# Steps 3 to 6 of two eight-batch stages as a hardware loop over pairs instead of unrolled code

### Which function is being tuned?

```
x = x + attention(layernorm(x))        # per batch: q k^T, softmax over 512, v, projection
x = x + ffn(layernorm(x))              # rms, router: top 4 of 16 experts, then for each expert
                                       #   h = t w1^T + b1; s = swiglu(h); acc += route * (s w2^T + b2)
x = x + mamba2(layernorm(x))           # conv of 4 taps, state-space scan over 512 rows, gate, rms, projection
x = x + ffn(layernorm(x))
```

### Which lines change?

A new helper, `skew_pairs`, takes the place of `skewed` at all eight places (GpSimd, ScalarE, VectorE and TensorE, in the attention and the state-space stage). Steps -1, 0, 1, 2 and 7 are still written out. Steps 3 to 6 become a hardware loop of two passes; a pass holds two steps, so that the parity stays a constant. In the loop, i is a register, and with it the semaphore values and the addresses that depend on the batch. Python tests such as `isinstance(b, int)`, by which one-time work is put at certain batches, are false there; those batches lie outside the loop.

```
-        def skewed(eng, step, before={}):
-            for i in range(-1, NB):
+        def skew_pairs(eng, step, before={}):
+            for i in range(-1, 3):
                 if i in before:
                     before[i]()
-                step(i, i % 2, i < NB - 1, i >= 0, i >= 1, i >= 2)
+                step(i, i % 2, True, i >= 0, i >= 1, i >= 2)
+            with eng.Fori(3, NB - 2, 2) as i:
+                step(i, 1, True, True, True, True)
+                step(i + 1, 0, True, True, True, True)
+            step(NB - 1, (NB - 1) % 2, False, True, True, True)
...
-            skewed(eng, step)
+            skew_pairs(eng, step)
```

More of the change, by code:

```diff
@@ L476, in step @@
                     router_chain(R1, i - 1)
-            skewed(eng, step, before={1: lambda: (late_constants(), ssm_weights()), 2: b2_parts})
+            skew_pairs(eng, step, before={1: lambda: (late_constants(), ssm_weights()), 2: b2_parts})
             def after_first(R, F):
@@ L1420, in step @@
                     weigh(F2, 0, 0)
-            skewed(eng, step, before={0: lambda: add_sum(F1, NB - 1, 0)})
+            skew_pairs(eng, step, before={0: lambda: add_sum(F1, NB - 1, 0)})
             ffn_all(R2, F2)
@@ L1905, in step @@
                     router_parts(R2, i - 2, bank(5), lambda: wait(eng, M["gT"], least(NT * i + 3, NT * NB)))
-            skewed(eng, step, before={0: first_chunks})
+            skew_pairs(eng, step, before={0: first_chunks})
             ffn_all(R2, F2)
```

### What does the profiler show before the change?

How to read it: one execution, slowest core, us unless ns; L and a number is a source line. 1 busy time by engine, 2 the same in 40 slices (tenths; PEclk the granted TensorE clock), 3 DMA queues, 4 the chain that set the end, 5 groups by cost and what they waited for, 6 DMA issues and landing times. The chain is left out here.

```text
span 753.1 us, 13026 instructions
## 1 busy us (share of the span) xinstructions
PE 713.9 (95%) x3800; PEld 578.2 (77%) x3800; DVE 630.8 (84%) x1484; ACT 571.2 (76%) x1082; POOL 281.0 (37%) x417
## 2 busy tenths in 40 slices
PE   4999999999998999978999999999899999899997
PEld 2678788888786878757888888888778887687885
DVE  3568887999898899856779899899869989978986
ACT  2667677888987888847777787777678888778885
POOL 2336454102224113005677677667741210521020
PEclk9999999999999999999999999999999999999999
DMA  8000012654554545200000000000046456545651
GB/s 261 8 2 3 5 36 71 216 197 153 196 194 153 171 169 196 93 0 1 2 1 2 3 3 1 9 3 1 31 163 210 168 192 216 182 146 173 228 196 44
DMA packets 29236, 77.19 MB, mean 102 GB/s; under 512 B 4883, under 2 KB 9454, under 8 KB 29166
## 3 DMA queue, kind: packets, MB, share of 16 engines
q1 hardware_dynamic: 29012, 76.36, 30.1%
q10 hardware_dynamic: 154, 0.00, 0.0%
HBM read 73.73 MB, written 2.62 MB: 101 GB/s over the span
## 5 line engine op out<-in xcount | busy, mean ns | idle before, releaser
L687 ACT ACTIVATE s_ring<-ps,b1T 128x512 f32<-128x512 f32 x256 | 173.4, 690 | 53.5 <-PE ps L1581 51.8
L1107 DVE SCALAR_TENSOR_TENSOR s_ring<-s_ring,top_col,r_all 128x1024 f32<-128x1024 f32 x128 | 167.7, 1311 | 29.1 <-ACT s_ring L687 28.7
L1114 DVE TENSOR_TENSOR s_lo<-s_ring,s_hi 128x1024 fp32r<-128x1024 f32 x128 | 162.0, 1265 | 3.0 <-ACT s_hi L693 3.0
L693 ACT ACTIVATE s_hi<-s_ring 128x1024 fp32r<-128x1024 f32 x128 | 135.1, 1056 | 6.0 <-DVE s_ring L1107 5.7
L1555 PE MATMUL ps<-s_hi,w_hi 128*128 128x512 f32 x256 | 102.3, 400 | 3.6 <-DVE s_lo L1114 3.6
L1579 PE MATMUL ps<-ffn_hi,w_hi 128*128 128x512 f32 x256 | 104.2, 407 | 0.0
L1557 PE MATMUL ps<-s_hi,w_lo 128*128 128x512 f32 x256 | 101.8, 398 | 0.0
L1556 PE MATMUL ps<-s_lo,w_hi 128*128 128x512 f32 x256 | 101.7, 397 | 0.0
L1580 PE MATMUL ps<-ffn_lo,w_hi 128*128 128x512 f32 x256 | 101.4, 396 | 0.0
L1581 PE MATMUL ps<-ffn_hi,w_lo 128*128 128x512 f32 x256 | 101.3, 396 | 0.0
L453 POOL CAST rows_r<-rows_f 80x512 fp32r<-80x512 f32 x16 | 20.7, 1295 | 143.1 <-DMA rows_f<-route_dram 143.1
(11 more groups left out here) (230 smaller groups left out, 1568.2 us busy)
## 6 DMA issues: line engine op xcount, KB each, us to landing
r_all<-route_dram SPq DMA_DIRECT2D x128, 512.0 KB, 3.9
out_dram<-X SPq DMA_DIRECT2D x8, 256.0 KB, 4.5
X<-in_L_attn_a_x_dram SPq DMA_DIRECT2D x1, 1536.0 KB, 11.0
rows_f<-route_dram SPq DMA_DIRECT2D x48, 32.0 KB, 3.0
w_rows<-in_L_ffn_mlp_w_dram SPq DMA_DIRECT2D x1, 1024.0 KB, 7.4
route_dram<-route_cols SPq DMA_DIRECT2D x64, 8.0 KB, 1.5
X<-in_L_attn_a_x_dram SPq DMA_DIRECT2D x2, 256.0 KB, 3.6
in_rows<-in_L_attn_b_W_in_dram SPq DMA_DIRECT2D x1, 384.0 KB
```

Of the source, the lines that this page charges most:

```text
L687: eng.activation(s_ring[q % NR][:, e % 2, :], bank(e % 4), ACT.Silu, bias=b1T[:, e:e + 1], scale=ALPHA).then_inc(F["act"], 1)
L693: eng.activation(s_hi[q % NR][:, :, :], s_ring[q % NR][:, :, :], ACT.Copy).then_inc(F["hi"], 1)
L1107: eng.scalar_tensor_tensor(out=s_ring[q % NR][:, :, :], in0=s_ring[q % NR][:, :, :], scalar=top_col[:, 0:1], in1=r_all[q % NR][:, :, :], o ...
L1114: eng.tensor_tensor(s_lo[q % NR][:, :, :], s_ring[q % NR][:, :, :], s_hi[q % NR][:, :, :].bitcast(F32), ALU.subtract).then_inc(F["lo"], 1)
```

### What were the times without the change?

| | |
|---|---|
| median of three runs | 756.54 us (754.81 to 758.5) |
| profiled execution, its own time | 754.81 us |
| its span in the trace | 753.1 us |
| busy PE / PE weight load | 713.9 / 578.2 us |
| busy VectorE / ScalarE / GpSimd | 630.8 / 571.2 / 281.0 us |
| instructions in the trace | 13026 |

### What happened to the run time?

Slower: a run takes 1.1% more time than it did.

The changed kernel takes 764.6 us (median, 763.29 to 765.02) against 755.67 us for the kernel before on the same chip: ratio 1.0111, 95% interval 1.0077 to 1.0146, some 8.4 us slower. The profiled execution took 764.16 us, with a span of 762.4 us.

The account below looks back on a forecast made before the run. The prediction took TensorE to bound the kernel where the change acts, with VectorE close behind. It added 7 us of register work and 3 us of jumps to 756.5 us: about 767 us, range 754 to 790.

Parts of the forecast that it names:

- the direction: Whole kernel: slower by over 0.5%, chance 0.65; within 0.5% 0.23; faster by over 0.5% 0.12.
- the two terms: Both skewed stages: register work not hidden, 6 to 8 us, and jumps back, 2 to 4 us, added to 756.5 us.
- TensorE bounds the stage, and VectorE is next to it: Skewed stages: TensorE busy 25 of 25 us or nearly so; VectorE 21.6 to 23.0 in the state-space stage.
- The change removes nothing of weight: Whole kernel: no matmul, vector work or transfer goes away, so there is nothing to win beyond noise.
- The forecast's way to a gain: Sequencers hide arithmetic and jumps, a shorter program spares ScalarE's fetch waits before attn: about 753 us; faster by over 0.5%, 0.12.
- Instruction loading "is no load worth naming": DMA engines: 31 and 39 instruction packets take 0.3% and 0.1% of the span, so a shorter program wins little.
- Register work at 6 to 8 us: Loop steps: semaphore and address arithmetic not hidden, 1 to 1.5 us per state-space step, 0.5 us in the attention stage.
- Jumps at 2 to 4 us in all: One jump back per engine and stage; on whichever engine is tightest, 1 to 2 us each.

### Why the direction was right and the two terms were not

The forecast was slower, about 767 us, and 764.6 us was measured. Both terms that made the sum were wrong, in opposite directions: some 7 us of register work, of which 1 to 2 us were found, and some 3 us of jumps, of which one alone took 6.45 us. That their sum came close is luck.

**The main cause** is one jump of one engine. VectorE's loop in the state-space stage has 355 instructions in its body. At the jump back its code is no longer at hand and is loaded again, as the lengths of the bodies and the instruction packets below show. VectorE stands still for 2.8 us, and in the changed kernel for another 1.15 us before the thirteenth instruction. TensorE, which bounds this stage, waits 3.02 us and then works at half its clock for some 6 us. The step with the jump takes 33.77 us instead of 27.32 us. These 6.45 us stand against 9.3 us between the two profiled executions and 8.4 us between the medians. With that one loop written out and the other seven kept, the kernel took 757.66 us against 756.57 us for the kernel before; with that loop run once, so that nothing jumps back, 756.94 us.

**TensorE bounds the stage, and VectorE is next to it: right.** TensorE was busy for about 25 of 25 us, and a stop of VectorE left it dry about 3 us later, when the work in hand was done.

**The change removes nothing of weight: right.** Busy time stayed the same on VectorE (630.8 us), and the transfer engines did not get less to do that mattered. The forecast's way to a gain, that a shorter program spares ScalarE's waits of up to 2.0 us ahead of `attn`, did not come about. They were 7.9 us in four before, and in the changed kernel:

```profile
ACT attn L636 <- issue: 8.0, 4, 2.0
```

**Instruction loading "is no load worth naming": the step that failed as a guide to the cost.** The forecast read the share of the transfer engines' time that instruction packets took (0.3% and 0.1%) and was right about that share. What costs after a jump is how long one load takes while nothing else is at hand. That is 2.8 us at a time, with no weight in any share: the changed kernel's rows still say 0.2% and 0.2%.

**Register work at 6 to 8 us: far too large.** It was put at 1 to 1.5 us for each state-space step and 0.5 us for each attention step. Steps outside the jump took 27.49 and 27.43 us instead of 27.32 us, so 0.1 to 0.2 us each, and an attention step 0.25 us more. The register operations take 30 to 90 ns each on the sequencer, and little of that shows in the steps. The seven other loops with all of theirs cost 1.3 us when VectorE's long one was written out, with an interval that reaches zero.

**Jumps at 2 to 4 us in all, spread over the tightest engines: too small, and wrongly spread.** Behind seven of the eight jumps the loop's next record came within 0.3 us. The eighth cost 6.45 us by the marks on TensorE. The forecast asked which engine was tight and not how long its loop's body was. It took about 92 instructions of VectorE for a step, but the profile's row that this came from counts busy ones alone, over 25 us (79 and 93 in two stretches); with register operations and waits the body had 355 in two steps, some 178 in each step of 27.3 us. Made one step long, 190 instructions, the same loop jumped three times with about 0.5 us of idle time each and the kernel took 758.22 us. Made 357 instructions long by idle waits, the attention loop, whose jump had been free, paused for 2.8 us. The Trainium skill says in "Runtime: NRT & Kernel Launch", section "Instruction fetch mechanics", that a taken branch whose target isn't in the current window of pages forces a fetch before execution can continue. These runs agree: 0.2 to 0.3 us with 177, 190 and 236 instructions, 2.8 us with 355 and 357, and a packet of instructions in the trace ahead of each restart after 2.8 us.

**The clock: not in the forecast.** TensorE fell to 1.2 GHz within a stretch of 3.02 us without work; the granted clock was 0.93 over 482 to 483 us and 0.50 behind that. After 2.24 us without work, with that loop alone in the kernel, it did not fall, and the step with the jump was 2.9 us over instead of 6.45. Moved by 64 instructions, the changed kernel lost its second pause, kept the clock at that place, and the step was 3.0 us over. In these executions the place of a jump's target in the program thus made the difference between 6.45 and about 3 us. The kernel's time hardly shows it: 1.0102 of the kernel before with the shift, 1.0111 without.

**What stays open.** Moved so, the kernel still took 762.95 us, 7.7 us by the ratio over the 755.05 us of the kernel before on its chip, though only 3.0 us of it lies in that step. In its profile and in that of the changed kernel the granted clock was 0.51 and 0.53 over 330 to 340 us, outside all loops; before it was 0.83, and with VectorE's loop written out 1.00. The mean granted clock of each execution gives a size. Of 26 executions of the kernel before, three had 0.989 or less; they took 759.0 us in the mean, the other 23 took 756.1. So clock lost in an execution goes with some 3 us (an estimate), in the kernel before too. Of the six executions of the shifted kernel five had 0.989 or less, of the 11 of the kernel before beside it none. Of the 30 of the three kernels in which VectorE's long loop was written out, run once or made one step long, 7 had. Why such a fall came in nearly every execution of the shifted kernel, and whether the change has any part in it, is open.

### What carries over to other kernels?

Before rolling a loop, count the instructions of its body on each engine, register operations and waits with them, and give the longest body of an engine close to the bound the first look: here one of 355 instructions paid 2.8 us or more at its jump, and those of 236 and fewer nearly nothing. Price the stop on the engine that waits for it, and add the clock that this engine may lose when it stands dry. A share of busy time or of queue load says nothing about a delay that happens once.

### What did the runs show of the hardware?

- VectorE's restart after a jump in a body of 355 to 357 instructions took 2.8 us in each of four kernels whose traces show it (2.74 to 2.87 us from the branch's end). Loads of 8 KB stood in the trace about 2.4 us apart, the first before VectorE went on.
- A second pause of 1.15 us, before the thirteenth record behind the jump, went away when all VectorE code was moved by 64 instructions. That fits blocks of 128 instructions, one for each 8 KB packet. An estimate from the kernel before is near it: 4954 records of the four engines other than TensorE stand against 39 such packets in the span, 127 to a packet (six more packets came ahead of the span).
- TensorE's loop had some 800 records of matmuls, weight loads and register work in its body, and its jump was free. The Trainium skill, "Runtime: NRT & Kernel Launch", section "Instruction fetch mechanics", gives TensorE a larger instruction memory (2048 instructions) than most others (512). That fits TensorE here, but VectorE paused with 355, below that figure, so as a safe length of a body the measurement decides: for VectorE it ended somewhere between 190 and 355.
- A wait on a semaphore that is already up, with an increment of its own, cost VectorE 0.11 us each in a row, five times the 21 ns of its record.
- The granted clock of TensorE stayed at 1.00 over a dry spell of 2.24 us, and stood at 0.50 after one of 3.02 us in the same place of the program.
